# Router computed inside the attention stage, its selection beside the projections of batch 0 and the rest between batch 0's units

## The edit

The router's stage and the stage of attention's constants are gone; their work is inside the attention stage. The router's weights are loaded first and its logits are TensorE's first work. VectorE finds the four experts (`router_odds`, `router_fourth`, `router_ties`) before the low halves of batch 0's queries and keys, and writes the selection behind them. TensorE counts it (`router_counts`) behind the projections of batch 0 and before its first scores. What is left of VectorE's work is in pieces (`router_step`) between the units of batch 0, which is now written out ahead of a loop over batches 1 and 2. GpSimd writes the constants and the zeros of `vp`, and scatters the 16 tiles of rows in the 12 groups of batches 1 to 3. Most of the router's tiles share the memory of attention's.

```diff
-def attention_constants_phase(nc, ident_b, block_b, head_mask, later, ones, count, floor):
...
-        attention_constants_phase(nc, ident_b, block_b, head_mask, later, ones, count, floor)
...
+            sp.dma_start(wr[:, :, :], wr_dram.rearrange("(k p) n -> p k n", p=P)).then_inc(wr_in, 16)
             sp.dma_start(w_raw[:, :, :], w_dram.rearrange("(k p) n -> p k n", p=P)).then_inc(w_in, 16)
...
             first_heads(0)
-            with sp.Fori(0, BATCH - 1) as b:
+            batch(0, True)
+            sp.wait_ge(blocked, 2)
+            for z in range(2):
+                sp.dma_start(expert_d[z], block_i[:, z:z + 1]).then_inc(stored, 16)
+            with sp.Fori(1, BATCH - 1) as b:
                 batch(b, True)
             batch(BATCH - 1, False)
+            sp.wait_ge(stored, 32)
...
+            pool.memset(keep[:, :, :], 1.0).then_inc(kept, 1)
+            for m, value in ((tri, 1.0), (ones_b, 1.0), (one32, 1.0), (ident_b, 0.0), (block_b, 0.0), (later, 1.0), (ones, 1.0),
+                             (floor, MASK_SCORE)):
+                pool.memset(m[:, :], value).then_inc(const, 1)
+            pool.wait_ge(kept, 1)
...
+            pool.memset(vp[:, :, :, :], 0.0).then_inc(pad_done, 1)
             pool.memset(stack[:, :, :, :].bitcast(F32), 0.0).then_inc(cleared, 1)
+            pool.iota(ci[:, :], pattern=[[-P, CPB]], base=SEQ - 1, channel_multiplier=-1).then_inc(counting, 1)
...
-            fetch_rows(0)
+            sends, first_send = (BATCH - 1) * GROUPS, GROUPS
             for b in range(BATCH):
                 for n in range(END):
                     g, r = divmod(n - LAG_PV - CPB + 2, GROUP * CPB)
                     if r == 0 and 0 < g <= GROUPS:
                         mask_terms(b, g - 1)
-                        t = b * GROUPS + g - 1
-                        if t + 1 < NT:
-                            fetch_rows(t + 1)
-                        send_rows(t)
+                        q = b * GROUPS + g - 1 - first_send
+                        if q == 0:
+                            pool.wait_ge(routed, 1)
+                            fetch_rows(0)
+                        for t in range(max(0, -(-q * NT // sends)), max(0, -(-(q + 1) * NT // sends))):
+                            if t + 1 < NT:
+                                fetch_rows(t + 1)
+                            send_rows(t)
             for r in range(RR):
                 pool.wait_ge(row_sent[r], 64 * NT // RR)
 
...
                 wait(pe, exp_done, (b - 1) * UNITS + UNITS - 3 + m)
+                if isinstance(b, int) and b == 0:
+                    pe.wait_ge(taken_l, m + 1)
                 split_matmuls(pe, sc[m][:, :], *operands(b, m)).then_inc(qk_done, 1)
...
+                if i == 0 and isinstance(b, int) and b == 0:
+                    pe.wait_ge(copied, 2)
...
+                    elif u == 2 and isinstance(b, int) and b == 0:
+                        pe.wait_ge(copied, 1)
...
+            router_logits()
             pe.wait_ge(w_lo_done, 1)
             for q in range(10):
                 next_batch(0, q)
-            with pe.Fori(0, BATCH - 1) as b:
+            router_counts()
+            batch(0, True)
+            with pe.Fori(1, BATCH - 1) as b:
                 batch(b, True)
...
+            for q in range(4):
+                take_logits(q)
+            router_odds()
+            act.wait_ge(bias_done, 1)
             for q in range(10):
                 next_batch(0, q)
-            with act.Fori(0, BATCH - 1) as b:
+            batch(0, True)
+            with act.Fori(1, BATCH - 1) as b:
                 batch(b, True)
...
+            def router_selection():
+                then(dve.tensor_tensor(eq[:, :, :], eq[:, :, :], pre[:, :, :], ALU.mult))
+                then(dve.tensor_tensor(gt[:, :, :], gt[:, :, :], eq[:, :, :], ALU.add))
+                dve.tensor_copy(gtb[:, :, :], gt[:, :, :]).then_inc(sel_done, 1)
+
+            def router_copies():
+                dve.wait_ge(counted, 1)
+                dve.tensor_copy(tot[:, :], tp[2][:, 0:EXPERTS]).then_inc(copied, 1)
+                dve.wait_ge(counted, 2)
+                dve.tensor_copy(pos[:, :, :], by_expert(pv[:, :])).then_inc(copied, 1)
...
+            def router_step(n):
+                if n == 3:
+                    then(dve.tensor_tensor(l[:, :, :], l[:, :, :], gt[:, :, :], ALU.mult))
+                if n == 7:
+                    router_shares()
+                if n == 11:
+                    then(dve.tensor_tensor(l[:, :, :], l[:, :, :], bc(s[:, :]), ALU.mult))
+                if n == 15:
+                    dve.wait_ge(counting, 8)
+                    dve.wait_ge(copied, 2)
+                    then(dve.tensor_tensor(over, tot[:, :].unsqueeze(2).broadcast_to([P, EXPERTS, NT]),
+                                           steps[:, :].unsqueeze(1).broadcast_to([P, EXPERTS, NT]), ALU.is_gt))
+                if n == 19:
+                    router_padded()
+                if n == 23:
+                    router_starts()
+                if n == 27:
+                    router_blocks()
+                if n == 35:
+                    then(dve.tensor_tensor(pre[:, :, :], pos[:, :, :], padded[:, :].unsqueeze(1).broadcast_to(every), ALU.add))
+                if n == 39:
+                    then(dve.scalar_tensor_tensor(pre[:, :, :], pre[:, :, :], 1.0, gt[:, :, :], ALU.add, ALU.mult))
+                if n in (43, 51):
+                    router_sorted((n - 43) // 8)
+                if n == 55:
+                    router_slots()
+                if n in (UNITS + 1, UNITS + 3):
+                    router_share((n - UNITS - 1) // 2)
...
+            def batch(b, more, routing=False):
...
+                    if routing:
+                        router_step(n)
...
+                if routing:
+                    router_share(2)
+                    router_share(3)
+                    dve.sem_inc(routed, 1)
...
+            router_odds()
+            router_fourth()
+            router_ties()
+            for q in range(9):
                 next_batch(0, q)
-            with dve.Fori(0, BATCH - 1) as b:
+            router_selection()
+            next_batch(0, 9)
+            router_copies()
+            batch(0, True, routing=True)
+            with dve.Fori(1, BATCH - 1) as b:
                 batch(b, True)
             batch(BATCH - 1, False)
...
-def router_phase(nc, xt_hi, xt_lo, wg_dram, ident, meta, slot_i, expert_d):
...
-        meta, slot_i = sb(feat, "meta", [P, NT, 3 * TOPK]), sb(feat, "slot_i", [P, NT, TOPK], mybir.dt.int32)
-        router_phase(nc, xt_hi, xt_lo, w_router, ident, meta, slot_i, expert_d)
-        attention_phase(nc, xt_hi, xt_lo, w_qkv, b_qk, b_v, w_o, b_o, ident, s1, meta, slot_i, xn1, sorted_d)
+        attention_phase(nc, xt_hi, xt_lo, w_qkv, w_router, b_qk, b_v, w_o, b_o, ident, s1, xn1, sorted_d, expert_d)
```

More of the change, by code:

```diff
@@ L1211, in attention_phase @@
-def attention_phase(nc, xt_hi, xt_lo, w_dram, b_dram, bv_dram, wo_dram, bo_dram, ident, s1_dram, meta, slot_i, xn_d, sorted_d):
+def attention_phase(nc, xt_hi, xt_lo, w_dram, wr_dram, b_dram, bv_dram, wo_dram, bo_dram, ident, s1_dram, xn_d, sorted_d, expert_d):
     with ExitStack() as ctx:
@@ L1220, in attention_phase @@
         ident_b, block_b = sb("ident_b", [P, P], BF), sb("block_b", [P, P], BF)
-        head_mask = sb("head_mask", [P, P // HW])
         later, ones = sb("later", [P, P]), sb("ones", [P, P])
         count, floor = sb("count", [P, CPB]), sb("floor", [P, CPB])
-        attention_constants_phase(nc, ident_b, block_b, head_mask, later, ones, count, floor)
         W = 3 * DM
@@ L1250, in attention_phase @@
         vt = sb("vt", [P, KT, SEQ])
+        BF16, I32 = mybir.dt.bfloat16, mybir.dt.int32
+        meta, slot_i = sb("meta", [P, NT, 3 * TOPK]), sb("slot_i", [P, NT, TOPK], I32)
+        every = [P, NT, EXPERTS]
+        by_expert = lambda flat: flat.rearrange("p (t e) -> p t e", e=EXPERTS)
+        wr = o[:, 0, :].rearrange("p (k n) -> p k n", k=KT)
+        wr_hi, wr_lo = (split[:, i, 0:DM].rearrange("p (k n) -> p k n", k=KT) for i in range(2))
+        spent = w_raw[:, :, :].rearrange("p k n -> p (k n)")
+        l, gt, eq = (by_expert(spent[:, i * NT * EXPERTS:(i + 1) * NT * EXPERTS]) for i in range(3))
+        pos, keep = (by_expert(s1[:, i:i + 2, :].rearrange("p t d -> p (t d)")) for i in (0, 2))
+        gtb = by_expert(sv[:, 0, :].bitcast(BF16))
         RR = 2
         row = sb("row", [P, RR, ROW])
+        pre = by_expert(row[:, :, :].rearrange("p r c -> p (r c)")[:, 0:NT * EXPERTS])
+        m8 = sb("m8", [P, NT, 8])
+        m, s, need = sb("m", [P, NT]), sb("s", [P, NT]), sb("need", [P, NT])
+        wt = pt_[0:EXPERTS, 1, 0, :, :].rearrange("p q t -> p (q t)")
+        tri, ones_b = sb("tri", [P, P], BF16), sb("ones_b", [P, P], BF16)
+        one32, padded, ends, tot = (sb(n, [P, EXPERTS]) for n in ("one32", "padded", "ends", "tot"))
```

(128 more changed lines are left out.)

148 lines of the change are left out of this document (removed).

## What the kernel has to compute

```python
xn = _layernorm(x, axis=-1)
s = _L1_attn_ref(xn, Wqkv, bqkv, Wo, bo)     # 16 heads of 16, 4 sequences of 512
g = _silu(_L1_ffn_ref(xn, gate, gate_up_proj, down_proj))
x = x + s * g
# _L1_ffn_ref: 32 experts, 4 of them for each token
router_logits = jnp.einsum('TD,DE->TE', x, gate)
routing_weights = jax.nn.softmax(router_logits.astype(jnp.float32), axis=-1)
top_k_weights, top_k_indices = jax.lax.top_k(routing_weights, TOP_K)
top_k_weights = top_k_weights / top_k_weights.sum(axis=-1, keepdims=True)
...
next_states = (next_states * router_weights[..., None]).sum(axis=1)
```

## Where the time went without the edit

| | us |
|---|---|
| median of 3 runs | 1824.6 |
| profiled execution, its own time | 1825.92 |
| its span in the trace | 1824.1 |
| TensorE busy in the span | 1625.3 (89%) |
| VectorE busy | 1374.0 (75%) |
| ScalarE busy | 1278.5 (70%) |
| GpSimd busy | 933.8 (51%) |

### Profiler output for the unedited kernel

One profiled execution on the slowest core, in us unless ns is written; L12 is line 12 of the kernel. 1 busy time (PEld: TensorE's weight loads), 2 busy tenths in 40 slices (PEclk: granted clock), 3 DMA queues, 4 the chain that ended last, 5 costly groups with the idle time before them and its releaser, 6 DMA issues. The chain is left out here.

```text
span 1824.1 us, 39722 instructions
## 1 busy us (share of the span) xinstructions
PE 1625.3 (89%) x11430; PEld 1367.3 (75%) x11431; DVE 1374.0 (75%) x2956; ACT 1278.5 (70%) x2405; POOL 933.8 (51%) x935
## 2 busy tenths in 40 slices
PE   7999799999999999999999999953599989959990
PEld 6888588888888888888888888852466666648870
DVE  6574599889989998998899889885485766824436
ACT  6543588888888888888888888831386876836661
POOL 0000377777777777777777777740131413226662
PEclk9999899999999999999999999976699999989995
DMA  4581211111111111111111111230233343359737
GB/s 124 144 224 47 56 49 48 36 42 47 44 29 47 47 36 42 47 47 34 41 45 47 36 42 37 72 122 20 61 78 80 78 93 89 80 161 321 234 98 230
DMA packets 155565, 148.35 MB, mean 81 GB/s; under 512 B 53192, under 2 KB 137935, under 8 KB 155347
## 3 DMA queue, kind: packets, MB, share of 16 engines
q1 hardware_dynamic: 123058, 101.34, 20.9%
q10 hardware_dynamic: 24016, 26.67, 5.3%
q0 software_dynamic: 8400, 19.29, 3.0%
HBM read 90.79 MB, written 47.91 MB: 76 GB/s over the span
## 5 line engine op out<-in xcount | busy, mean ns | idle before, releaser
L996 DVE SCALAR_TENSOR_TENSOR ssm_y<-ssm_px,ssm_prm,ssm_y 128x511 f32<-128x511 f32 (+2 forms) x384 | 286.3, 746 | 17.1 <-ACT ssm_y L896 8.1
L1129 POOL TENSOR_TENSOR ssm_t<-ssm_t 128x384 f32<-128x384 f32 x128 | 133.1, 1040 | 157.8 <-DVE ssm_t L1043 157.8
L896 ACT ACTIVATE ssm_y<-ssm_px,ssm_prm 128x512 f32<-128x512 f32 x128 | 99.4, 777 | 112.6 <-PE ssm_px L56 112.5
L1141 POOL TENSOR_TENSOR ssm_h_lo<-ssm_t,ssm_h_hi 128x512 fp32r<-128x512 f32 x128 | 164.9, 1288 | 12.2 <-ACT ssm_h_hi L937 10.7
L1549 ACT ACTIVATE at_pe_<-at_sc,at_nm 128x128 f32<-128x128 f32 (+3 forms) x256 | 136.1, 545 | 49.4 <-DVE at_nm L1631 45.8
L1120 POOL TENSOR_TENSOR ssm_xw<-ssm_xdt,ssm_tab 128x384 f32<-128x384 f32 x128 | 106.1, 829 | 121.7 <-DVE ssm_xdt L1005 121.7
L1135 POOL TENSOR_TENSOR ssm_t<-ssm_t,ssm_sg 128x512 f32<-128x512 f32 x128 | 165.4, 1292 | 0.0
L1147 POOL TENSOR_TENSOR sq_acc<-sq_acc,ssm_sq 128x512 f32<-128x512 f32 x128 | 164.9, 1289 | 0.1
L913 ACT ACTIVATE ssm_pd<-ssm_pd 128x1024 f32<-128x1024 f32 x128 | 129.9, 1015 | 45.8 <-PE ssm_pd L798 45.6
L54 PE MATMUL ssm_po<-ssm_wo_hi,ssm_h_hi 128*128 128x256 f32 x512 | 155.6, 304 | 3.6 <-POOL ssm_h_lo L1141 3.6
L1013 DVE TENSOR_TENSOR ssm_m_t<-ssm_pd,dyn 128x1024 f32<-128x1024 f32 x128 | 156.0, 1219 | 2.3 <-ACT ssm_pd L917 2.3
(11 more groups left out here) (343 smaller groups left out, 4984.9 us busy)
## 6 DMA issues: line engine op xcount, KB each, us to landing
ssm_er<-ecum SPq DMA_DIRECT2D x256, 96.0 KB, 2.7
sorted<-blank ACTq DMA_DIRECT2D x1, 12730.0 KB
moe_xr<-sorted SPq DMA_DIRECT2D x23, 536.0 KB
at_stack<-at_split SPq DMA_DIRECT2D x192, 64.0 KB
first_raw<-in_w_xg SPq DMA_DIRECT2D x16, 512.0 KB, 3.7
moe_pl<-planes SPq DMA_DIRECT2D x32, 256.0 KB, 4.9
ssm_wo_raw<-in_w_out SPq DMA_DIRECT2D x16, 257.0 KB, 3.1
moe_w<-in_f_gate ACTq DMA_DIRECT2D x8, 384.0 KB, 7.6
```

The costliest lines, as they stand in the source:

```text
L996: dve.scalar_tensor_tensor(y[:, j % 2, i:SEQ], px[:, 0:SEQ - i], prm[:, j, 3 - i:4 - i], y[:, j % 2, i:SEQ], ALU.mult, ALU.add).then_inc(t ...
L1129: pool.tensor_tensor(t2[:, j % R, P:SEQ], t2[:, j % R, P:SEQ], t1[:, j % 2, :], ALU.add).then_inc(hs_done, 1)
L1141: pool.tensor_tensor(h_lo[:, j % 2, :], h[:, j % R, :], h_hi[:, j % 2, :].bitcast(F32), ALU.subtract)\
```

## A guess before measuring

One engine at a time bounds the stretch before the first row maximum, TensorE the loop behind it (59.54 of 65 us busy). -39 for the chain and +6 given back make -33 us, 1791.6; predicted 1792, range 1785 to 1802.

## Measured

| | before | after |
|---|---|---|
| median | 1824.13 us (4 runs, 1822.43 to 1825.01) | 1790.76 us (4 runs, 1788.61 to 1794.07) |
| span of the profiled execution | 1824.1 us | 1792.2 us |
| TensorE, VectorE busy | 1625.3, 1374.0 us | 1624.9, 1370.5 us |

The account below looks back on a forecast made before the run.

Parts of the forecast that it names:

- the serial chain: From the router's logits to attention's first row maximum: that maximum near 1270.1 instead of 1309.1, 39 us gone.
- three parts: Work taken out of the chain before the first row maximum: 17.7 us, 12 us and 9.8 us.
- the second half of the selection: VectorE's router work from 1262.76 to 1280.41, 17.7 us, moves between the units of batch 0.
- the projections: TensorE's projections of batch 0, 9.8 us, run beside the selection's first half on VectorE.
- attention's weights and constants: Ahead of batch 0's projections: barrier, constants, weight load and its split, 12 us, run beside the logits.
- The order at the end of the chain: Before batch 0: selection's first half, low halves, its other three operations, TensorE's counts, then first scores near 1269.2.
- The counts: TensorE's router counts stand ahead of batch 0's first scores, 0.6 and 3.3 us.
- The pieces in batch 0: Of 17.7 us of VectorE work moved into batch 0, a third, 5.5 us, is put on the end.
- The sends: GpSimd's sixteen row sends in twelve slots instead of sixteen cost 0.5 us.
- way to the other side: Sends hold GpSimd back 3 us in twelve groups, VectorE's pieces stall scores 17.7 us: 1839; slower by over 0.2%: 0.02.

## Afterwards

### Why the prediction was right, and which of its terms were not

**The main cause** of the 33.4 us is that the serial chain between the last write of the features and the first row maximum of attention fell from 73.7 to 34.4 us. The prediction put that at 39 us, from VectorE's timeline before; it was 39.3. It named three parts, and each was put back alone. With the second half of the selection ahead of batch 0 the chain is 18.3 us longer (17.7 named) and the kernel takes 1810.05 us; with the projections held until the first half of the selection is done, 8.5 us longer (9.8 named) and 1798.27; with attention's weights and constants held until the logits' products are done, 7.2 us longer (12 named, with the barriers and the split) and 1800.64. The three add up to 34.0 of the 39.3; the barriers were not tried by themselves, so 5.3 us have no run of their own.

**The order at the end of the chain** was forecast as selection, then TensorE's counts, then the first scores at once. That held: VectorE waits 3.11 us for the counts and finds the first scores ready. The counts were put at 3.9 us; TensorE took 4.2 from the first to the last, at a granted clock of 0.50 (1.2 GHz).

**The pieces in batch 0** were put at 5.5 us. This term was too large. Batch 0 with them takes 74.4 us and starts at full clock, and batches 1 and 2 undisturbed, at full clock, take 71.8 to 71.9, so they cost 2.5 us. That is an inference from other batches of the loop; no run has batch 0 at full clock without them. Nor is even that seen in the total, for a reason that the prediction did not have. Before, TensorE stood still for 3 us right ahead of batch 0's first scores and ran the next 6.5 us at 0.50. The first eight units of that batch took 9.6 us, against 6.9 in batches 1 and 2, and the whole batch 74.5 us. Now the low clock falls on the counts, and TensorE goes from them to the scores without a wait and enters batch 0 at 1.00. With the second half of the selection put between the counts and batch 0, TensorE stood still for 17.84 us, and batch 0, without pieces, took 74.5 us again. The low price does not extend: 8.6 us of further work in the same places cost 6.3 us in that batch and 4.2 in the next.

**The sends** were put at 0.5 us for sixteen tiles in twelve slots. This step failed: with the new schedule alone the kernel before is 1.0020 times as long (1.0011 to 1.0029), 3.6 us. The prediction had the mechanism, but only as its way to the other side with 3 us in each group. The traces show it in one group of twelve, the first. Of the four groups that send two tiles it is the one with no fetch made ahead. There GpSimd is occupied for 16 us, VectorE waits 1.64 us for it and TensorE 2.00 us. With one tile moved to the next group batch 1 falls from 74.0 to 71.8 us. That explains 2.2 of the 3.6 us; for the other 1.4 no row shows a wait for the sends.

So the mechanism of the gain was right, and the nearness of the sum is partly luck, as two wrong terms cancel: 3 us too much for the pieces, or 5.5 with the warmer clock, and 3 us too little for the sends. With the measured terms, -39.3 for the chain, +2.5 and -2.6 for batch 0 and +3.6 for the sends, it is -35.8 us; the medians give -33.4. The rest, 2.4 us, is of the size of what TensorE's clock does at the ends of batches, where 20 matmuls take 4.7 us at clock 1.00 or 6.2 at 0.72. In the two traces the four ends together take 20.1 us before and 25.5 after, the largest part of what the loop gives back; the trace after is that of the slowest of its four runs. The longer form comes once in the trace before and in all four batches after, but the run with more VectorE work in batch 0 shows 4.6 to 4.7 in its last three batches. So I do not tie it to the change, and it stays open.

### What to carry to other kernels

Where a serial stage on one engine stands ahead of a stage that does not need its result, read the gain from the timeline: the length of the new chain, not the busy time that moves. Small pieces of another engine's work between the units of a full loop cost about a quarter of their length here at 9 us in 64 units, but three quarters for the next 9, and more in the batch behind. Look also at what the limiting engine does just ahead of its full loop: here short work that the chain needed anyway took the low clock, and the loop began at full clock. When work is put into fewer slots, look at the fullest slot and the time to the next thing that engine must do: the average slot had room, the first one did not.

### What the runs showed of the hardware

A stop of TensorE costs behind the gap too. In the trace before, it ended the projections of batch 0 at a granted clock of 1.00, stood still for 3 us, and ran the next 6.5 us at 0.50. In the changed kernel it was busy 6.84 of 6.90 us at 1.00 and then stopped for 2.00 us inside the loop; the next 2.5 us ran at 0.50, and the whole 7.5 us behind the stop at a mean of 0.77:

```profile
1394.90:1402.40 7.50, 7.50 (x48) 4.75 (x47) 5.65 (x21) 6.94 (x22) 3.46 (x4) 0.77 0.28 86
```

With one tile moved out of that slot, the same units have no such stop and run at 1.00.

The Trainium skill, "TensorE: Matmul & The Clock Gate", Part 1, says that the default state is throttled and activity releases the throttle. The 0.50 behind the stops and the 1.00 that comes back while TensorE stays at work agree with it.

A scatter of 128 rows that GpSimd issues shows 1.0 us in the profile and about 1.3 from one to the next; the buffer it read from came free 1.89 us after the record of the fourth had ended, and 3.54 us after it in the run with more VectorE work in batch 0. The Trainium skill, "Perfetto Trace Analysis", "DMA Instruction — SWDGE (GPSIMD)", says that such a record ends when the descriptors are made, not when the data has moved; the wait of 1.89 us behind the record's end agrees.
